# Norms in groups, and the first source stage inside the degree look-up, in a four-layer graph network

### What does this kernel compute?

```python
def _edge_norm(edge_index, n_nodes, dtype):
    src, dst = (edge_index[0], edge_index[1])
    w = (src != dst).astype(dtype)
    deg = jax.ops.segment_sum(w, src, num_segments=n_nodes)
    dis = jnp.where(deg > 0, jax.lax.rsqrt(jnp.maximum(deg, 1.0)), 0.0)
    return (src, dst, dis[src] * dis[dst] * w)

def _cheb_conv(x, src, dst, norm, W0, W1, b):
    msg = norm[:, None] * x[src]
    Tx1 = -jax.ops.segment_sum(msg, dst, num_segments=x.shape[0])
    return x @ W0 + Tx1 @ W1 + b
...
h = jnp.maximum(_layernorm(x, axis=-1), 0.0)
x = x + _L0_gnn_ref(h, edge_index, ...)   # two _cheb_conv with ReLU
h = jnp.maximum(_layernorm(x, axis=-1), 0.0)
x = x + _L1_gnn_ref(h, ...)               # gated update
...                                       # FiLM layer, then sum of neighbours
```

### Which lines change?

- s0a starts its loads block by block, each as soon as Degrees has kept that block; five of its places stand behind Table, 25 stand one beside each place of Look, and the last four behind Look.
- Norms are made by a new stage in groups of two look-up blocks (8 of 100 columns); each group's gathers count on one of three semaphores. s0a's message scaling waits for its group.
- Look has 1.3 places of "n" a block, not 2.2; the places left over are spread over the stages behind.
- Fetch moves beside the last s0a places and d0a; d0a loads a block as soon as Fetch has kept it.
- In Degrees the one-hot rows of the high part of the index are made by two operations of 128x512 a block instead of eight of 128x128; edges whose ends are the same get a part out of range in Setup, which replaces the multiplication by `apart`.

```diff
@@ -286,13 +286,14 @@
...
+        self.source_ready, self.scales = source_ready, scales
...
@@ -382,7 +383,9 @@
         e = self.e
 
         def load(b):
-            if b == 0 and self.before is not None:
+            if self.source_ready is not None:
+                self.source_ready(sp, b)
+            elif b == 0 and self.before is not None:
                 self.before.finished(sp)
...
         def load_window(b):
+            if b == 0 and self.source_ready is not None and self.before is not None:
+                self.before.finished(sp)
...
+                if self.scales is not None:
+                    self.scales.wait(dve, b)
                 by, op = self.message_scale[0:self.rows, b * TPB:(b + 1) * TPB].unsqueeze(2).to_broadcast([self.rows, TPB, P]), ALU.mult
             nc.vector.tensor_tensor(self.msg(b), tiles(self.p_m(b)[0:self.rows, :]), by, op).then_inc(self.msg_ready.sem, 1)
...
@@ -1022,8 +1029,12 @@
             nc.vector.tensor_tensor(self.flag[:, T:2 * T], dst[:, :], c.columns["dst_long_before"][:, :], ALU.is_equal)
             nc.vector.tensor_tensor(c.b_last[:, :], c.rows["b_neigh"][:, :], c.rows["b_self"][:, :], ALU.add).then_inc(self.split, 1)
             dve.wait_ge(self.split, 1)
-            nc.vector.tensor_copy(c.part[:, :], self.part_i[:, :])
+            nc.vector.tensor_scalar(self.away[:, :], c.apart[:, :], -2.0 * P, 2.0 * P, ALU.mult, ALU.add)
+            nc.vector.tensor_copy(c.part[:, T:4 * T], self.part_i[:, T:4 * T])
             nc.vector.tensor_reduce(self.some[:, :], self.flag[:, :], mybir.AxisListType.X, ALU.max).then_inc(self.flagged, 1)
+            dve.wait_ge(self.flagged, 1)
+            nc.vector.tensor_tensor(c.part[:, 0:T], self.part_i[:, 0:T], self.away[:, :], ALU.add).then_inc(self.flagged, 1)
+            dve.wait_ge(self.flagged, 2)
...
-    D = 4
+    D, DB = 3, 2
...
-    def hi(self, i, k):
-        at = (i % self.D * 2 + k) * P
-        return self.hot_hi[:, at:at + P]
+    def hi(self, b, k):
+        at = (b % self.DB * 2 + k) * BLK
+        return self.hot_hi[:, at:at + BLK]
...
@@ -1114,15 +1125,20 @@
         nc, c = self.nc, self.c
 
         def one_hot(b):
-            T = c.tiles
-            for i in range(b * TPB, (b + 1) * TPB):
+            T, first = c.tiles, b * TPB
+            if b >= self.DB:
+                dve.wait_ge(self.added, (b - self.DB + 1) * TPB)
+            for k in range(2):
+                of = c.part[:, 2 * k * T + first:2 * k * T + first + TPB]
+                nc.vector.tensor_tensor(tiles(self.hi(b, k)), over_tiles(c.count_row[:, 0:P]), of.unsqueeze(2).to_broadcast([P, TPB, P]),
+                                        ALU.is_equal)
+            for i in range(first, first + TPB):
                 if i >= self.D:
                     dve.wait_ge(self.added, i - self.D + 1)
-                nc.vector.tensor_scalar(self.hi(i, 0), c.count_row[:, 0:P], c.part[:, i:i + 1], c.apart[:, i:i + 1], ALU.is_equal, ALU.mult)
-                nc.vector.tensor_scalar(self.lo(i, 0), c.count_row[:, :], c.part[:, T + i:T + i + 1], None, ALU.is_equal)
-                nc.vector.tensor_scalar(self.hi(i, 1), c.count_row[:, 0:P], c.part[:, 2 * T + i:2 * T + i + 1], None, ALU.is_equal)
-                nc.vector.tensor_scalar(self.lo(i, 1), c.count_row[:, :], c.part[:, 3 * T + i:3 * T + i + 1], None, ALU.is_equal).then_inc(
-                    self.hot, 1)
+                for k in range(2):
+                    last = nc.vector.tensor_scalar(self.lo(i, k), c.count_row[:, :], c.part[:, (2 * k + 1) * T + i:(2 * k + 1) * T + i + 1],
+                                                   None, ALU.is_equal)
+                last.then_inc(self.hot, 1)
         return [(0, one_hot)]
...
@@ -1130,7 +1146,7 @@
             for i in range(b * TPB, (b + 1) * TPB):
                 pe.wait_ge(self.hot, i + 1)
                 for k in range(2):
-                    last = self.nc.tensor.matmul(self.banks[k][:, :], self.hi(i, k), self.lo(i, k), start=i == 0,
+                    last = self.nc.tensor.matmul(self.banks[k][:, :], self.hi(b, k)[:, i % TPB * P:(i % TPB + 1) * P], self.lo(i, k), start=i == 0,
                                                  stop=i == self.c.tiles - 1)
                 last.then_inc(self.added, 1)
         return [(0, add)]
@@ -1244,20 +1260,33 @@
 
 
 
+    G, D = 2, 3
+
     def __init__(self, w, c, table, regs):
         self.w, self.c, self.nc, self.count, self.table, self.regs = w, c, w.nc, c.tiles // TPB, table, regs
-        self.looked, self.looked_side = w.sem("look_looked"), w.sem("look_side")
+        self.found, self.looked_side = [w.sem(f"look_found{i}") for i in range(self.D)], w.sem("look_side")
+
+    def closes(self, b):
+        return b % self.G == self.G - 1 or b == self.count - 1
+
+    def wait(self, eng, g):
+
+        blocks = sum(min(self.G, self.count - k * self.G) for k in range(g % self.D, g + 1, self.D))
+        eng.wait_ge(self.found[g % self.D], 16 * 2 * TPB * blocks)
 
     def gpsimd(self, pool):
         nc, c = self.nc, self.c
 
         def look(b):
+            g = b // self.G
+            if b % self.G == 0 and g >= self.D:
+                self.wait(pool, g - self.D)
             for i in range(b * TPB, (b + 1) * TPB):
                 for to, name in ((c.at_src, "src_columns"), (c.at_dst, "dst_columns")):
                     nc.gpsimd.indirect_dma_start(
                         out=to[:, i], out_offset=None, in_=c.table,
                         in_offset=bass.IndirectOffsetOnAxis(ap=c.columns[name][:, i:i + 1], axis=0),
-                        bounds_check=c.table.shape[0] - 1, oob_is_err=False).then_inc(self.looked, 16)
+                        bounds_check=c.table.shape[0] - 1, oob_is_err=False).then_inc(self.found[g % self.D], 16)
             if b == self.count - 1:
                 with pool.If(c.spread_on(pool, "pool", self.regs) != 0):
                     for i in range(c.side_tiles):
@@ -1267,6 +1296,71 @@
                             bounds_check=c.table.shape[0] - 1, oob_is_err=False).then_inc(self.looked_side, 16)
 
         return [(0, look)]
+
+
+class Norms(Stage):
+
+
+    def __init__(self, w, c, look, scratch):
+        self.w, self.c, self.nc, self.count, self.look = w, c, w.nc, look.count, look
+        self.least, self.least_dst, self.some, self.root, self.power, self.gate = (scratch(c.tiles) for _ in range(6))
+        self.link, self.rooted, self.scaled = (w.sem(f"norm_{n}") for n in ("link", "rooted", "scaled"))
+        self.last_lag = 2
+
+    def group(self, b):
+        return b // self.look.G
+
+    def columns(self, b):
+        return slice(self.group(b) * self.look.G * TPB, (b + 1) * TPB)
+
+    def wait(self, eng, b):
+
+        eng.wait_ge(self.scaled, self.group(b) + 1)
+
+    def vector(self, dve):
+        nc, c = self.nc, self.c
+
+        def begin(b):
+            if self.look.closes(b):
+                g, at = self.group(b), self.columns(b)
+                self.look.wait(dve, g)
+                out_src, out_dst = c.at_src[:, at, 0], c.at_dst[:, at, 0]
+                nc.vector.tensor_scalar(self.least_dst[:, at], out_dst, 1.0, None, ALU.max)
+                nc.vector.tensor_scalar(self.some[:, at], out_dst, 1.0, None, ALU.min).then_inc(self.link, 1)
+                dve.wait_ge(self.link, 8 * g + 1)
+                nc.vector.scalar_tensor_tensor(self.least[:, at], out_src, 1.0, self.least_dst[:, at], ALU.max, ALU.mult).then_inc(self.link, 1)
+                nc.vector.scalar_tensor_tensor(self.gate[:, at], out_src, 1.0, self.some[:, at], ALU.min, ALU.mult).then_inc(self.link, 1)
+
+        def end(b):
+            if self.look.closes(b):
+                g, at = self.group(b), self.columns(b)
+
+                def step(k):
+                    dve.wait_ge(self.link, 8 * g + k)
+
+                dve.wait_ge(self.rooted, g + 1)
+                step(3)
+                nc.vector.reciprocal(self.power[:, at], self.root[:, at]).then_inc(self.link, 1)
+                step(4)
+                nc.vector.tensor_tensor(self.some[:, at], self.power[:, at], self.power[:, at], ALU.mult).then_inc(self.link, 1)
+                step(5)
+                nc.vector.scalar_tensor_tensor(self.root[:, at], self.some[:, at], -0.5, self.least[:, at], ALU.mult, ALU.mult).then_inc(self.link, 1)
+                step(6)
+                nc.vector.scalar_tensor_tensor(self.least_dst[:, at], self.root[:, at], 1.5, self.power[:, at], ALU.add, ALU.mult).then_inc(self.link, 1)
+                step(7)
+                nc.vector.tensor_tensor(self.some[:, at], self.least_dst[:, at], self.gate[:, at], ALU.mult).then_inc(self.link, 1)
+                step(8)
+                nc.vector.scalar_tensor_tensor(c.minus_norm[:, at], self.some[:, at], -1.0, c.apart[:, at], ALU.mult, ALU.mult).then_inc(self.scaled, 1)
+
+        return [(2, end), (1, begin)]
+
+    def scalar(self, act):
+        def root(b):
+            if self.look.closes(b):
```

(58 more changed lines are left out.)

### What did one profiled run look like?

How to read it: one execution, slowest core, us unless ns; L and a number is a source line. 1 busy time by engine, 2 the same in 40 slices (tenths; PEclk the granted TensorE clock), 3 DMA queues, 4 the chain that set the end, 5 groups by cost and what they waited for, 6 DMA issues and landing times. The chain is left out here.

```text
span 2906.1 us, 52054 instructions
## 1 busy us (share of the span) xinstructions
PE 2331.7 (80%) x14940; PEld 1877.0 (65%) x14940; DVE 2191.1 (75%) x8469; ACT 1749.0 (60%) x4428; POOL 1242.2 (43%) x1193
## 2 busy tenths in 40 slices
PE   4678845779678958899999999559999998877663
PEld 0156634767577846666777666358899997766552
DVE  7979946768445628998888899768888877887541
ACT  0269944668335546766555566346666668899741
POOL 5767777710570048822111122266544100065076
PEclk9989977989899969999999999779999999999897
DMA  2467645988788965554444444424444438954672
GB/s 76 121 206 222 217 116 151 291 253 232 205 249 228 292 180 153 167 168 153 131 145 134 127 148 149 136 83 126 123 134 137 119 95 233 272 161 147 159 209 69
DMA packets 626104, 488.23 MB, mean 168 GB/s; under 512 B 51242, under 2 KB 514597, under 8 KB 625812
## 3 DMA queue, kind: packets, MB, share of 16 engines
q1 hardware_dynamic: 593044, 453.29, 52.8%
q0 software_dynamic: 32768, 31.53, 4.8%
HBM read 291.59 MB, written 213.95 MB: 174 GB/s over the span
## 5 line engine op out<-in xcount | busy, mean ns | idle before, releaser
L234 POOL TENSOR_TENSOR b_g_ln_rstd<-b_g_ln_var,minus_half 128x4 f32<-128x4 f32 x126 | 154.8, 1228 | 490.6 <-DVE b_g_ln_var L218 490.6
L246 ACT ACTIVATE c_n_hn<-c_n_x,c_n_ln_shift,c_n_ln_rstd 128x128 f32<-128x128 f32 x784 | 326.2, 510 | 0.2 <-issue 0.2
L442 POOL DMA_INDIRECT c_arena<-d_x,at_src x100 | 99.5, 995 | 306.0 <-DMA c_arena<-s_x 280.7
L1705 ACT ACTIVATE b_g_zn<-b_p_y,b_g_ln_rstd 128x128 f32<-128x128 f32 x504 | 144.1, 372 | 102.1 <-POOL b_g_ln_rstd L234 102.1
L1764 PE MATMUL b_p_y<-b_center,b_g_eT 128*128 128x128 f32 x1008 | 198.9, 279 | 5.9 <-DVE b_g_eT L1602 5.9
L442 POOL DMA_INDIRECT b_e_x<-d_x,at_src x100 | 111.8, 1118 | 198.9 <-DMA b_e_x<-s_x 171.4
L1765 PE MATMUL b_p_y<-b_center,b_g_nT 128*128 128x128 f32 x1008 | 195.7, 276 | 0.0
L2092 PE MATMUL c_n_t<-ident,c_n_hn 128*128 128x128 f32 x784 | 120.8, 277 | 91.8 <-ACT c_n_hn L246 48.3
L442 POOL DMA_INDIRECT a_e_x<-d_h,at_src x100 | 99.7, 997 | 187.0 <-DMA a_e_x<-s_h 158.7
L1986 PE MATMUL c_p_f<-c_w_w_film,c_arena 128*128 128x256 f32 x800 | 176.8, 379 | 0.0
L1764 PEld LDWEIGHTS b_p_y<-b_center,b_g_eT 128*128 128x128 f32 x1008 | 152.7, 190 | 32.0 <-DVE b_g_eT L1602 28.4
(11 more groups left out here) (283 smaller groups left out, 7532.7 us busy)
## 6 DMA issues: line engine op xcount, KB each, us to landing
n_x<-a_n_y SPq DMA_DIRECT2D x98, 256.0 KB
n_h<-a_n_h SPq DMA_DIRECT2D x98, 256.0 KB, 3.7
b_g_h<-n_h SPq DMA_DIRECT2D x98, 256.0 KB, 3.1
b_g_x<-n_x SPq DMA_DIRECT2D x98, 256.0 KB, 3.6
n_x<-b_g_y SPq DMA_DIRECT2D x98, 256.0 KB, 2.0
c_n_x<-n_x SPq DMA_DIRECT2D x98, 256.0 KB, 3.5
a_n_x<-in_x SPq DMA_DIRECT2D x97, 256.0 KB, 4.0
out<-c_n_y SPq DMA_DIRECT2D x97, 256.0 KB, 3.4
```

What stands on the lines that cost most here:

```text
L234: self.nc.gpsimd.tensor_tensor(self.part(self.m.rstd, b)[:, 0], self.part(self.m.var, b)[:, 0], minus_half[0:self.rows, :], ALU.pow).then_ ...
L246: last = self.nc.scalar.activation(out[:, t], x[:, t], ACT.Relu, bias=self.column(self.m.shift, b, t), scale=self.column(self.m.rstd, b, t))
L442: nc.gpsimd.indirect_dma_start(out=self.x(b)[:, t], out_offset=None, in_=table, in_offset=bass.IndirectOffsetOnAxis(ap=column(b * TPB + t) ...
L1705: last = nc.scalar.activation(self.zn[0:n, i % self.GD, t], self.p_y[i % 2][0:n, t * P:(t + 1) * P], ACT.Copy, scale=self.ln.m.rstd[0:n, i ...
```

### How long did it take before?

| what | us |
|---|---|
| time, median of 3 runs (2905.1 to 2913.75) | 2908.6 |
| the profiled execution's own time | 2907.81 |
| its span in the trace | 2906.1 |
| VectorE busy / TensorE busy / ScalarE busy | 2191.1 / 2331.7 / 1749.0 |

### What was predicted before the run?

The prediction took transfers behind the look-up as the bound: nearly the same 144 MB at 267 GB/s takes 540 us against 598, so the phase ends some 50 us sooner, at 2855 us, range 2805 to 2890.

### What happened to the run time?

New time over old: 0.9761, so faster.

The time fell from 2906.85 us (four runs of the kernel before beside it) to 2838.27 us, a ratio of 0.9761 with a 95% interval of 0.9748 to 0.9774: 68.6 us sooner. The forecast was 2855 us, 53.6 us under the 2908.6 us known then; the measured time lies in its range.

What follows compares the result with a forecast made beforehand.

Steps and rivals of the forecast that it cites:

- The gathers still end near 450 us: End of the degree look-up: GpSimd's gathers were to finish near 450 us, with source blocks and node places planned beside them.
- The forecast had 220: VectorE's work in the look-up, source blocks, 32 node places and small norm operations: about 220 us, under 268 of gathers.
- The wide one-hot rows free VectorE, but I count nothing for them: Degree stage before the look-up: wide operations free VectorE, but GpSimd's own gathers set that stretch, so no gain was counted.
- What goes is the 47 us hole: From 400 us to the look-up's end: VectorE's and ScalarE's nearly idle 47 us disappear, along with the 153 us source stage.
- The trace moves 144 MB; at 267 GB/s that takes 540 us: Behind the look-up, from 447 to 1045 us: nearly the same bytes at the last stretch's rate take 540 us, against 598.
- allows about as much: Stages behind the look-up: TensorE, busy 102 to 136 us in each, was said to permit about the time the bytes give.
- some 50: End of the first phase: it was to come some 50 us sooner, giving 2855 us.
- The fetch alone paces the first destination stage at 144 us: First destination stage: GpSimd's 112 destination-row gathers alone were to set its pace, at 144 us.
- The other side: Behind the look-up: at only 229 GB/s the bytes take 629 us, ending near 2940 us; slower was given 0.07.

### Why was the prediction right, and where its sum was not?

**The main cause.** GpSimd's indirect gathers run in a row through the whole first phase: the source rows, the degrees of the edges' ends (the look-up), the destination rows, and the repair gathers of the second source stage. The look-up took 261 to 268 us and the repair gathers 130 us in all eight profiled executions, whatever ran beside them. Nearly all of the phase is the sum of the gathers plus two long waits in which GpSimd has nothing to gather because a destination stage has yet to end. The change cut the first of these waits from 156.8 to 56.8 us. It could do so because the first source stage, moved under the look-up, no longer stands between the look-up and the first destination stage, and because that stage takes its rows block by block as they are gathered. Against the 100 us stand 15 us by which the gathers of those rows now take longer (143.6 to 158.7) and 23.4 us by which the second wait grew (171.4 to 194.8), since the node blocks pushed out of the look-up stand in that stage now; 7 us came from an earlier and shorter look-up, of which the earlier start, 3.3 us, is no more than executions of the changed kernel and its variants differ by (178.7 to 183.2 us). Together that is 69 us, which is what was measured. With the destination stage put back behind all its gathers, and the source stage left under the look-up, the kernel took 2912.13 us, as long as the kernel before (2912.34): moving the source stage alone is worth nothing. What the norms in groups do alone was not measured; they let the source stage's messages be made under the look-up.

**"The gathers still end near 450 us"**: right; 442 us. The look-up had room for the source blocks and 32 node places, VectorE being busy 216 of 263 us. The forecast had 220 (32 places of 3.8 us make 122 us there, not 124; nothing hangs on it).

**"The wide one-hot rows free VectorE, but I count nothing for them"**: right. With the narrow ones put back the kernel took 2835.66 us, no longer than with the wide ones, though VectorE's busy time up to the look-up rose by 7.7 us. The Trainium skill, "VectorE: DVE Perf Modes", section "The TRN2 errata — SBUF-src ops pay a fixed extra latency per instruction", has (N+151)/0.96 ns for a float32 tensor_tensor add, 691 ns for 512 elements; the trace has 680 ns for the wide comparison of 16-bit rows with a float32 operand, so it agrees nearly.

**"What goes is the 47 us hole"**: the step that named the hole as something won was wrong. The kernel before with its hole filled by 12 more node blocks gained 13 us, not 47. By its trace that came mostly from the node blocks missing later: each of the two waits for a destination stage is 7 us shorter, for three blocks fewer in that stage.

**"The trace moves 144 MB; at 267 GB/s that takes 540 us"**: the number held, 541 us from the end of the look-up to phase two, and the reason did not. With 13 MB less to move in the same stretch it still took 539 us, the rate falling from 271 to 247 GB/s. So the rate was not the limit, though the DMA engines showed a busy share of 0.98 and 0.99 in the last two stretches. In its place stands the sum of the chain: 216 us to the repair gathers, 130 us of gathers that took 129.8 to 130.0 us in every one of these eight executions, whatever ran beside them, and 195 us of waiting for the last destination stage. In that last wait TensorE is busy 177 of 195 us, so the forecast's aside that TensorE "allows about as much" may lie nearer to the limit than its bytes; no run took TensorE's work away alone. That the number held is luck: the chain's sum came out beside it, while with 13 MB less the bytes ask for 46 us that did not come. (598 less 540 is 58 us, of which the forecast kept "some 50"; 61 were measured in this part.)

**"The fetch alone paces the first destination stage at 144 us"** (the fetch is the 112 gathers of destination rows): wrong in size and in kind. From the first of these gathers to the end of the stage it took 215.6 us, and with half of the gathers left out still 203.0. It is set mostly by its own blocks and the node places among them. Which engine does it was not settled: TensorE, VectorE and ScalarE are each busy 46 to 52 of the 57 us at its end.

**The other side**, that the later stages keep only 229 GB/s and the time ends near 2940 us, rested on the same byte sum and falls with it; the last two stretches had 290 and 265 GB/s.

Part of the 23 us given back comes off again: with ten more node blocks under the look-up the kernel took 2821.49 us, 0.9709 of before (0.9691 to 0.9727), and the wait for the last destination stage fell from 194.8 to 186.9 us.

### What carries over to other kernels?

Find the engine whose work runs in a chain of fixed pace and add up its waits: in this kernel GpSimd is only 43% busy, and its two long waits tell where time can be won, while filling a hole of 47 us on three busier engines won 13 us. What ends such a wait is the next thing to find. The Trainium skill, "Perfetto Trace Analysis", section "Optimization Strategy", says that interleaving regimes with different most-contended engines may improve performance. These runs agree only where the interleaving lets the chain's next link start sooner, since the source stage under the look-up gave nothing until the destination stage no longer waited for all of its rows. A rate in GB/s near the highest seen is no limit until a run with fewer bytes is faster.

### What did the runs show of the hardware that was not expected?

DMA engines with a mean busy share of 0.98 to 0.99, at 290 and 265 GB/s, did not hold the kernel: with 13 MB of 147 taken away from the whole part behind the look-up, the share fell to 0.90 and 0.93 and the two stretches kept their 130 and 195 us.

A gather cost GpSimd nearly the same whatever it fetched: on average 1008 to 1017 ns for 128 table rows of two words, 999 ns for 128 rows of 128 words (the repair gathers), 985 ns for 112 such rows (the destination rows), and 0.30 us between two of them. In the degree stage, gathers of 128 rows of 128 words took 1077 ns. The Trainium skill, "Perfetto Trace Analysis", section "Summary: the profiler window per engine type", says that the window of such a transfer ends when its descriptors are made, not when the data has moved. The trace agrees: the last gather of the old look-up ends in its record at 449.3 us, GpSimd starts the next 0.30 us later, and VectorE, which waits for the data, starts at 450.75 us.
